# One mask and one split for the whole convolution output, instead of two halves each

## The chip, the cores and the metric

The kernel runs on one core of a Trainium2 chip. The metric is the device time of one execution in microseconds (us). A core has TensorE (PE; its weight loads are shown apart as PEld), VectorE (DVE), ScalarE (ACT), GpSimd (POOL) and SyncE (SP, which here issues all DMAs). They run their own instruction lists side by side and wait for one another through semaphores.

## What is computed

x is 128 x 64 x 1024 (batch, channel, length). Each channel gets a long convolution along the length with a kernel of its own, made from 64 complex modes; input and output are masked by a length for each batch row. The result goes through a linear layer of 1024 x 1024 with bias and a low-rank addition of eight experts, of which the two with the highest router logits are used, and is added to x.

```
u_m    = u * mask
kernel = 2 * real(sum_n C' * exp(dtA * position))      # one per channel
y      = causal_conv(u_m, kernel) + u_m * D
y      = y * mask
base   = y @ W_base.T + b_base
w      = softmax(top 2 of y @ W_router.T)
lora   = sum_e w_e * (y @ A_e.T) @ B_e.T * 2
out    = x + base + lora
```

## The kernel before

The length of 1024 is cut into eight chunks of 128 (NC = 8, HALF = 4). A loop body, called head below, works on one channel i; four heads (j = 0 to 3) make one turn of the loop, 15 turns run in the loop and the last four heads are written out. Products keep the precision of 32 bits by splitting each operand into a high part (rounded, F32R, made on ScalarE) and a low part (the rest, a subtraction on VectorE or GpSimd), and doing three matmuls: high by high, high by low, low by high.

The convolution is blocked. Inside a chunk it is a Toeplitz matmul (`toep`), and from chunk to chunk a state of 128 rows is carried: VectorE multiplies and adds (L722, L730), ScalarE makes the cross terms (L507, L508). `conv` (L939 to L954) writes its result into two PSUM banks, `ps_y[0]` and `ps_y[1]`, one for each half of the chunks.

For each head i + 1 the result of the convolution then passes three steps while TensorE is in head i:
- `mask_y` (L732 to L736) on VectorE: `ym = ps_y * mask_cols`, one instruction for each half, each behind its own half of the convolution.
- `split_y` (L526 to L529) on ScalarE: `y_hi`, one instruction for each half, each behind its own mask.
- `low_y` (L275 to L279): `y_lo = ym - y_hi`, the first half on VectorE, the second on GpSimd, each behind its own half of `y_hi`.

The orders of all engines are written out by hand. VectorE in head i: state steps of i + 1, `split_u` (u_lo, L709), `route` (L747 to L761, ends with hw), both masks, `low_y` of the first half, in heads with j = 2 inside the loop `k_step` 0 (L689, copies the sums of the next group's convolution kernels from PSUM), `split_hw` (hwt_lo, L767), in the same heads `k_step` 1 to 3 (L692, L696, L699), two state steps of i + 2, three output sums (L776). TensorE in head i: `linear` on the first four chunks for the three segments of columns in the order 2, 0, 1, then segment 2 to its end, the convolution of i + 1, the input product of i + 2, and

```
                if j == 2 and t is not None:
                    sum_k(t + 1)
                linear(j, 0, range(HALF, HALF + 2))
                if j == 2 and t is not None:
                    pe.wait_ge(ksum_chain, KSUM_STEPS * (t + 1) + 1)
                turn_hw(i)
```

then the rest of the segments with `lora` (L968 to L973, which waits for hwt_lo). `turn_hw` (L966) transposes hw into PSUM; ScalarE takes its high part (L589, hwt_hi), VectorE the low part. The wait on `ksum_chain` is for L689. The next head's first `linear` is segment 2, whose bank comes free with the first L776.

GpSimd in head i: the low part of the second half of the states of i + 1 (L272), `low_f`, `low_y` of the second half (L278), `add_bias` (L424, adds the bias to x in the slots), the low part of the first half of the states of i + 2, and in heads with j = 0 the next group's tables (L255 to L266). In heads with j = 0 GpSimd's decay (L428) and VectorE's theta (L668) begin the tables.

Of the kernel before, what the change touches and what calls it, by code (L numbers as in the profile page):

```python
# [7 lines left out]
F32 = mybir.dt.float32  # L8
# [3 lines left out]
ALU = mybir.AluOpType  # L12
ACT = mybir.ActivationFunctionType

P = 128
BANK = 512
# [10 lines left out]
def s4d_lora_ffn(nc, x, xt, lengths, prm, skip, w_all, b_base, b2, out):  # L27
# [5 lines left out]
    NC = L // P  # L33
# [3 lines left out]
    HALF = NC // 2  # L37
# [10 lines left out]
    UNROLL = 4  # L48
# [20 lines left out]
    with ExitStack() as ctx:  # L69
        def sb(name, shape, dt=F32):  # L70
            return ctx.enter_context(nc.sbuf_tensor(name, shape, dt))

        def sem(name):
            return ctx.enter_context(nc.semaphore(name))
# [6 lines left out]
        mask_cols = sb("mask_cols", [P, NC, P])  # L81
# [16 lines left out]
        ym = sb("ym", [P, NC, P])  # L98
        y_hi = sb("y_hi", [P, 2, NC, P], F32R)
        y_lo = sb("y_lo", [P, 2, NC, P], F32R)  # L100
        tab = sb("tab", [P, UNROLL, TROW])
        toep = sb("toep", [P, UNROLL, 2, P], F32R)
# [46 lines left out]
        def bank(name):  # L149
            return ctx.enter_context(nc.psum_tensor(name, [P, BANK], F32))  # L150

        ps_base = [bank(f"ps_base{s}") for s in range(3)]
        ps_y = [bank(f"ps_y{s}") for s in range(2)]
        ps_u = [bank(f"ps_u{s}") for s in range(2)]
        ps_h = bank("ps_h")
        k_bank = ps_h[0:2, P:P + GP * P]
# [57 lines left out]
        conv_done = sem("conv_done")  # L214
        y_masked = sem("y_masked")
        y_hi_ready = sem("y_hi_ready")
# [18 lines left out]
        def i_left(i, ahead):  # L235
            return not isinstance(i, int) or i + ahead < H
# [36 lines left out]
                                 ALU.subtract).then_inc(s_lo_ready, 1)  # L273

        def low_y(engine, i, j, half):  # L275
            engine.wait_ge(y_hi_ready, 2 * i + half + 1)
            c = slice(half * HALF, (half + 1) * HALF)
            engine.tensor_tensor(y_lo[:, j % 2, c, :], ym[:, c, :], y_hi[:, j % 2, c, :].bitcast(F32),  # L278
                                 ALU.subtract).then_inc(y_lo_ready[half], 1)  # L279
# [6 lines left out]
        chunked = "p (c n) -> p c n"  # L286
# [181 lines left out]
        def _(act):  # L468
# [54 lines left out]
                    cross_terms(i, j, c)  # L523
                split_state(i, 1)

            def split_y(i, j, half):  # L526
                act.wait_ge(y_masked, 2 * i + half + 1)
                c = slice(half * HALF, (half + 1) * HALF)
                act.activation(y_hi[:, j % 2, c, :], ym[:, c, :], ACT.Copy).then_inc(y_hi_ready, 1)  # L529

            act.wait_ge(const_ready, 1)
            preload(ACT.Sin)
# [31 lines left out]
            split_state(0, 1)  # L564
            act.wait_ge(tab_loaded[1], 16)
            split_gf(1, 1)
            split_y(0, 0, 0)
            split_y(0, 0, 1)
            early_states(1, 1)
            split_u(2, 2, 32)  # L570
            act.wait_ge(tab_loaded[2], 16)
# [2 lines left out]
            def head(i, j, t=None):  # L574
                if i_left(i, 1):
                    late_states(i + 1, j + 1)
                if j == 0 and t is not None:
                    preload(ACT.Sin)
                    group_sincos(t + 1)
                    preload(ACT.Exp)  # L580
                act.wait_ge(below_ready, i + 1)
                act.activation(weight[:], below[:], ACT.Exp).then_inc(weight_ready, 1)  # L582
                if j == 0 and t is not None:
                    group_decay(t + 1)
                if i_left(i, 1):
                    split_y(i + 1, j + 1, 0)
                    split_y(i + 1, j + 1, 1)
                act.wait_ge(hw_turned, i + 1)
                act.activation(hwt_hi[:], ps_h[:, 0:P], ACT.Copy).then_inc(hwt_hi_ready, 1)  # L589
                if i_left(i, 2):  # L590
                    early_states(i + 2, j + 2)
                if i_left(i, 3):
                    loads = 16 * (H // 2) if t is None else 32 * t + 32 + 16 * ((j + 1) // 2)
                    if t is None:
                        loads = 16 * ((i + 3) // 2 + 1)
                    split_u(i + 3, j + 3, loads)
                    turned = 16 * (H // UNROLL) if t is None else 16 * t + 16 + 16 * ((j + 3) // UNROLL)
                    act.wait_ge(tab_loaded[(j + 3) % UNROLL], turned)
                    split_gf(i + 3, j + 3)
# [8 lines left out]
        def _(dve):  # L608
# [120 lines left out]
                dve.wait_ge(cross_ready, (NV - 1) * i + c)  # L729
                dve.tensor_tensor(state[:, c, :], state[:, c, :], cross, ALU.add).then_inc(state_chain, 1)  # L730

            def mask_y(i, half):  # L732
                dve.wait_ge(conv_done, 2 * i + half + 1)
                c = slice(half * HALF, (half + 1) * HALF)
                dve.tensor_tensor(ym[:, c, :], ps_y[half][:].rearrange(chunked, c=HALF),  # L735
                                  mask_cols[:, c, :], ALU.mult).then_inc(y_masked, 1)  # L736

            def route(i):
                done = [0]
# [40 lines left out]
            s = [v[:, 0:HP] for v in small]  # L780
# [99 lines left out]
                                     in1=b2_hi[:].bitcast(F32), op0=ALU.mult, op1=ALU.subtract).then_inc(dve_low, 1)  # L880
            dve.wait_ge(dve_low, DVE_UNITS + 1)
            dve.wait_ge(masks_ready, NC)
            mask_y(0, 0)
            mask_y(0, 1)
            low_y(dve, 0, 0, 0)
            state_step(1, 1, 1)
            state_step(1, 1, 2)
# [1 line left out]
            def head(i, j, t=None):  # L889
                g = None if t is None or j != 0 else t + 1  # L890
                if i_left(i, 1):
                    for c in range(3, NV):
                        state_step(i + 1, j + 1, c, g)
                if g is not None:
                    angle_step(g, 8)
                if i_left(i, 2):
                    split_u(i + 2, j + 2)
                    split_g(i + 2)
                route(i)
                if i_left(i, 1):  # L900
                    mask_y(i + 1, 0)
                    mask_y(i + 1, 1)
                    low_y(dve, i + 1, j + 1, 0)
                if j == 2 and t is not None:
                    k_step(t + 1, 0)
                split_hw(i)
                if j == 2 and t is not None:
                    for n in range(1, K_STEPS):
                        k_step(t + 1, n)
                if i_left(i, 2):  # L910
                    state_step(i + 2, j + 2, 1)
                    state_step(i + 2, j + 2, 2)
                sum_out(i, j, 0)
                sum_out(i, j, 1)
                sum_out(i, j, 2)
# [8 lines left out]
        def _(pe):  # L924
# [14 lines left out]
            def conv(i, j, half):  # L939
                c = slice(half * HALF, (half + 1) * HALF)  # L940
                if half == 0:

                    pe.wait_ge(s_hi_ready, 2 * i + 2)
                for n, (part, u) in enumerate(((0, u_hi), (0, u_lo), (1, u_hi))):
                    pe.matmul(ps_y[half][:], toep[:, j % UNROLL, part, :], u[:, j % 2, c, :],  # L945
                              start=(n == 0), stop=False)
                a, b = (0, HALF - 1) if half == 0 else (HALF - 1, NV)
                if half == 0:
                    pe.wait_ge(f_lo_ready, i + 1)
                pe.wait_ge(s_lo_ready, 2 * i + half + 1)  # L950
                for n, (f, s) in enumerate(((f_hi, s_hi), (f_hi, s_lo), (f_lo, s_hi))):
                    mm = pe.matmul(ps_y[half][:, BANK - (b - a) * P:BANK], f[:, j % 2, :], s[:, a:b, :],  # L952
                                   start=False, stop=(n == 2))
                mm.then_inc(conv_done, 1)  # L954
# [124 lines left out]
```

## Time and profile before

| | |
|---|---|
| median of 3 runs | 1244.97 us (1244.8 to 1245.41) |
| profiled execution | 1245.25 us, span 1243.1 us |
| TensorE granted clock | 1.0 of full speed over the span |
| PE busy | 1185.4 us, 95% |
| DVE busy | 815.8 us, 66% |
| ACT busy | 639.1 us, 51% |
| POOL busy | 545.9 us, 44% |
| L735, masks | 128 instructions, 81.9 us, 680 ns each |
| L529, y_hi | 128 instructions, 78.8 us, 632 ns each |
| L278, y_lo | 64 on VectorE, 44.3 us; 64 on GpSimd, 82.5 us |

The profile is of one execution. Busy time is the time in which an engine had an instruction at work; two neighbours can overlap by some hundredths of a microsecond, so that one is shown to start before the one ahead of it ends. Where the timeline merges neighbours of one kind (x2) its duration runs from the first start to the last end. In brackets behind an instruction stands how long its engine was idle before it, and whom it waited for. The time outside the span is 2.1 us.

### The profile page before, as it was taken

The numbers are of one execution on the slowest core, as the hardware profiler recorded it, in microseconds if no ns is written. First come the engines' busy times: TensorE is split into PE (matmuls) and PEld (weight loads), VectorE is DVE, ScalarE is ACT, GpSimd is POOL, SyncE is SP. The second block draws the span as 40 slices with busy tenths as digits, with TensorE's granted clock in tenths as the row PEclk, the third lists the DMA queues.
The fourth block names the chain that finished last, engine by engine and source line by source line (L and its number), as shares of the span: only waits on it lengthen the run. The fifth ranks groups of instructions, "written<-read, shape, count | busy, mean of one in ns | idle before, by whom it ended". The sixth has DMA issues, their size and how long they took to land.

```text
span 1243.1 us, 22693 instructions
## 1 busy us (share of the span) xinstructions
PE 1185.4 (95%) x6496; PEld 1129.0 (91%) x6496; DVE 815.8 (66%) x2413; ACT 639.1 (51%) x1533; POOL 545.9 (44%) x506
## 2 busy tenths in 40 slices
PE   1599999999999999999999999999999999999998
PEld 0599999999999999999999999999999999999998
DVE  8766667566676666667576676666667576666663
ACT  5564645445464554645455464554645455463450
POOL 1563633535354353633535354353534535354331
PEclk9999999999999999999999999999999999999999
DMA  5433323424323333323423323332323423323310
GB/s 200 172 93 105 114 82 116 131 76 123 118 77 114 123 99 95 118 87 108 131 81 118 118 84 106 123 106 89 121 90 102 131 88 111 118 92 99 123 38 34
DMA packets 65714, 132.16 MB, mean 106 GB/s; under 512 B 6436, under 2 KB 39972, under 8 KB 65700
## 3 DMA queue, kind: packets, MB, share of 16 engines
q1 hardware_dynamic: 65700, 132.00, 33.3%
q8 instruction: 6, 0.10, 0.0%
q14 instruction: 8, 0.07, 0.0%
HBM read 89.80 MB, written 42.17 MB: 106 GB/s over the span
## 4 chain that ended last, share of the span: by engine, by line
PE 88%; DVE 6%; issue 2%; ACT 1%; POOL 1%; DMA 1%; DVEq 0%; ACTq 0%
PE ps_base L959 61%; PE ps_y L945 7%; PE ps_y L952 6%; PE ps_u L935 6%; PE ps_base L971 6%; DVE k_full L692 2%; POOL w_lo L436 1%; PE ps_h L977 1%; PE ps_h L966 1%; ACT ps_y L508 1%; DVE state L730 1%; DVE slots L776 1%; PE ps_h L927 0%; DVE state L722 0%; DVE k_split L696 0%
## 5 line engine op out<-in xcount | busy, mean ns | idle before, releaser
L959 PE MATMUL ps_base<-w_hi,y_hi 128*128 128x388 f32 (+1 forms) x1536 | 531.5, 346 | 12.8 <-DVE slots L776 12.8
L959 PE MATMUL ps_base<-w_lo,y_hi 128*128 128x388 f32 (+1 forms) x1536 | 520.9, 339 | 0.0
L959 PE MATMUL ps_base<-w_hi,y_lo 128*128 128x388 f32 (+1 forms) x1536 | 520.3, 339 | 0.0
L959 PEld LDWEIGHTS ps_base<-w_hi,y_hi 128*128 128x128 f32 x1536 | 289.2, 188 | 27.7 <-issue 23.5
L272 POOL TENSOR_TENSOR s_lo<-state,s_hi 128x512 fp32r<-128x512 f32 x127 | 165.3, 1302 | 303.9 <-ACT s_hi L513 301.6
L959 PEld LDWEIGHTS ps_base<-w_lo,y_hi 128*128 128x128 f32 x1536 | 289.2, 188 | 0.0
L959 PEld LDWEIGHTS ps_base<-w_hi,y_lo 128*128 128x128 f32 x1536 | 288.8, 188 | 0.0
L278 POOL TENSOR_TENSOR y_lo<-ym,y_hi 128x512 fp32r<-128x512 f32 x64 | 82.5, 1289 | 316.7 <-ACT y_hi L529 316.7
L507 ACT ACTIVATE ps_y<-state,tab 64x128 f32<-64x128 f32 x384 | 139.8, 364 | 136.9 <-DVE state L730 133.2
L730 DVE TENSOR_TENSOR state<-state,ps_y 128x128 f32<-128x128 f32 x384 | 110.2, 287 | 152.0 <-ACT ps_y L508 149.9
L529 ACT ACTIVATE y_hi<-ym 128x512 fp32r<-128x512 f32 x128 | 78.8, 632 | 153.4 <-DVE ym L735 153.4
L424 POOL TENSOR_TENSOR slots<-slots,bias_rows 128x1024 f32<-128x1024 f32 x64 | 153.8, 2404 | 0.0
L508 ACT ACTIVATE ps_y<-state,tab 64x128 f32<-64x128 f32 x384 | 142.1, 370 | 4.9
L722 DVE SCALAR_TENSOR_TENSOR state<-state,tab,ps_u 128x128 f32<-128x128 f32 x384 | 132.3, 345 | 10.4 <-ACT state L499 1.3
L776 DVE TENSOR_TENSOR slots<-ps_base,slots 128x388 f32<-128x388 f32 (+1 forms) x192 | 94.9, 509 | 54.2 <-PE ps_base L971 52.9
L945 PE MATMUL ps_y<-u_hi,toep 128*128 128x512 f32 x256 | 101.8, 397 | 13.3 <-ACT s_hi L513 13.3
L582 ACT ACTIVATE weight<-below 128x8 f32<-128x8 f32 x64 | 13.1, 205 | 168.4 <-DVE below L749 168.4
L513 ACT ACTIVATE s_hi<-state 128x384 fp32r<-128x384 f32 (+1 forms) x128 | 74.1, 579 | 48.2 <-DVE state L730 48.2
L747 DVE COPY logit<-ps_base 128x8 f32<-128x8 f32 x64 | 10.6, 166 | 122.5 <-PE ps_base L959 122.5
L709 DVE TENSOR_TENSOR u_lo<-xt_slot,u_hi 128x1024 fp32r<-128x1024 f32 x64 | 84.2, 1315 | 0.2 <-issue 0.2
L735 DVE TENSOR_TENSOR ym<-ps_y,mask_cols 128x512 f32<-128x512 f32 x128 | 81.9, 680 | 2.2 <-PE ps_y L952 2.1
L489 ACT ACTIVATE u_hi<-xt_slot 128x1024 fp32r<-128x1024 f32 x64 | 66.8, 1044 | 0.0
(132 smaller groups left out, 1576.5 us busy)
## 6 DMA issues: line engine op xcount, KB each, us to landing
xt_slot<-in_xt_dram SPq DMA_DIRECT2D x64, 512.0 KB, 3.9
slots<-in_x_dram SPq DMA_DIRECT2D x64, 512.0 KB, 3.4
out_dram<-slots SPq DMA_DIRECT2D x63, 512.0 KB, 2.9
tab_dram<-comb SPq DMA_DIRECT2D x64, 129.5 KB, 2.4
toep<-k_dram SPq DMA_DIRECT2D x64, 128.0 KB, 3.2
tab<-tab_dram SPq DMA_DIRECT2D x63, 129.5 KB, 3.3
slots<-in_w_all_dram SPq DMA_DIRECT2D x8, 580.0 KB, 5.5
ym<-in_b_dram SPq DMA_DIRECT2D x1, 512.0 KB, 9.1
```

The lines of the kernel that those rows point to most:

```text
L272: engine.tensor_tensor(s_lo[:, a:b, :], state[:, a:b, :], s_hi[:, a:b, :].bitcast(F32), ALU.subtract).then_inc(s_lo_ready, 1)
L278: engine.tensor_tensor(y_lo[:, j % 2, c, :], ym[:, c, :], y_hi[:, j % 2, c, :].bitcast(F32), ALU.subtract).then_inc(y_lo_ready[half], 1)
L424: pool.tensor_tensor(x_slot(j), x_slot(j), bias_rows[:], ALU.add).then_inc(x_biased, 1)
L507: act.activation(cross[0:N, :], state[N:P, c - 1, :], ACT.Copy, scale=lam[N:P])
L508: act.activation(cross[N:P, :], state[0:N, c - 1, :], ACT.Copy, scale=lam[0:N]).then_inc(cross_ready, 1)
L709: dve.tensor_tensor(u_lo[:, j % 2, :, :], xt_slot[:, j % 2, :, :], u_hi[:, j % 2, :, :].bitcast(F32), ALU.subtract).then_inc(u_lo_ready, 1)
L722: dve.scalar_tensor_tensor(out=state[:, c, :], in0=state[:, c - 1, :], scalar=tab[:, j % UNROLL, LAM_RE:LAM_RE + 1], in1=v_chunk(c), op0=A ...
L730: dve.tensor_tensor(state[:, c, :], state[:, c, :], cross, ALU.add).then_inc(state_chain, 1)
L735: dve.tensor_tensor(ym[:, c, :], ps_y[half][:].rearrange(chunked, c=HALF), mask_cols[:, c, :], ALU.mult).then_inc(y_masked, 1)
L776: dve.tensor_tensor(x_slot(j)[:, a:b], ps_base[s][:, 0:b - a], x_slot(j)[:, a:b], ALU.add).then_inc(out_ready[s], 1)
L945: pe.matmul(ps_y[half][:], toep[:, j % UNROLL, part, :], u[:, j % 2, c, :], start=(n == 0), stop=False)
L959: mm = pe.matmul(ps_base[s][:, 0:SEG[s + 1] - SEG[s]], y[:, j % 2, c, :], w[:, c, SEG[s]:SEG[s + 1]], start=(c == 0 and n == 0), stop=(c = ...
```

## The change

Both PSUM banks of the convolution are allocated as one tensor, so that one instruction can read across them. VectorE masks all 1024 columns in one instruction, behind both halves of the convolution; ScalarE makes all of `y_hi` in one, behind that mask. `y_masked` and `y_hi_ready` count one for each channel and not two. The two instructions of `low_y` stay as they are, on VectorE and GpSimd, each on half of the columns, but both now wait for the one split. The matmuls and all orders stay.

```diff
--- before.py
+++ after.py
@@ -150,7 +150,8 @@
             return ctx.enter_context(nc.psum_tensor(name, [P, BANK], F32))
 
         ps_base = [bank(f"ps_base{s}") for s in range(3)]
-        ps_y = [bank(f"ps_y{s}") for s in range(2)]
+        ps_y_all = ctx.enter_context(nc.psum_tensor("ps_y", [P, 2 * BANK], F32))
+        ps_y = [ps_y_all[:, s * BANK:(s + 1) * BANK] for s in range(2)]
         ps_u = [bank(f"ps_u{s}") for s in range(2)]
         ps_h = bank("ps_h")
         k_bank = ps_h[0:2, P:P + GP * P]
@@ -273,7 +274,7 @@
                                  ALU.subtract).then_inc(s_lo_ready, 1)
 
         def low_y(engine, i, j, half):
-            engine.wait_ge(y_hi_ready, 2 * i + half + 1)
+            engine.wait_ge(y_hi_ready, i + 1)
             c = slice(half * HALF, (half + 1) * HALF)
             engine.tensor_tensor(y_lo[:, j % 2, c, :], ym[:, c, :], y_hi[:, j % 2, c, :].bitcast(F32),
                                  ALU.subtract).then_inc(y_lo_ready[half], 1)
@@ -523,10 +524,9 @@
                     cross_terms(i, j, c)
                 split_state(i, 1)
 
-            def split_y(i, j, half):
-                act.wait_ge(y_masked, 2 * i + half + 1)
-                c = slice(half * HALF, (half + 1) * HALF)
-                act.activation(y_hi[:, j % 2, c, :], ym[:, c, :], ACT.Copy).then_inc(y_hi_ready, 1)
+            def split_y(i, j):
+                act.wait_ge(y_masked, i + 1)
+                act.activation(y_hi[:, j % 2, :, :], ym[:], ACT.Copy).then_inc(y_hi_ready, 1)
 
             act.wait_ge(const_ready, 1)
             preload(ACT.Sin)
@@ -564,8 +564,7 @@
             split_state(0, 1)
             act.wait_ge(tab_loaded[1], 16)
             split_gf(1, 1)
-            split_y(0, 0, 0)
-            split_y(0, 0, 1)
+            split_y(0, 0)
             early_states(1, 1)
             split_u(2, 2, 32)
             act.wait_ge(tab_loaded[2], 16)
@@ -583,8 +582,7 @@
                 if j == 0 and t is not None:
                     group_decay(t + 1)
                 if i_left(i, 1):
-                    split_y(i + 1, j + 1, 0)
-                    split_y(i + 1, j + 1, 1)
+                    split_y(i + 1, j + 1)
                 act.wait_ge(hw_turned, i + 1)
                 act.activation(hwt_hi[:], ps_h[:, 0:P], ACT.Copy).then_inc(hwt_hi_ready, 1)
                 if i_left(i, 2):
@@ -729,11 +727,10 @@
                 dve.wait_ge(cross_ready, (NV - 1) * i + c)
                 dve.tensor_tensor(state[:, c, :], state[:, c, :], cross, ALU.add).then_inc(state_chain, 1)
 
-            def mask_y(i, half):
-                dve.wait_ge(conv_done, 2 * i + half + 1)
-                c = slice(half * HALF, (half + 1) * HALF)
-                dve.tensor_tensor(ym[:, c, :], ps_y[half][:].rearrange(chunked, c=HALF),
-                                  mask_cols[:, c, :], ALU.mult).then_inc(y_masked, 1)
+            def mask_y(i):
+                dve.wait_ge(conv_done, 2 * i + 2)
+                dve.tensor_tensor(ym[:], ps_y_all[:].rearrange(chunked, c=NC), mask_cols[:],
+                                  ALU.mult).then_inc(y_masked, 1)
 
             def route(i):
                 done = [0]
@@ -880,8 +877,7 @@
                                      in1=b2_hi[:].bitcast(F32), op0=ALU.mult, op1=ALU.subtract).then_inc(dve_low, 1)
             dve.wait_ge(dve_low, DVE_UNITS + 1)
             dve.wait_ge(masks_ready, NC)
-            mask_y(0, 0)
-            mask_y(0, 1)
+            mask_y(0)
             low_y(dve, 0, 0, 0)
             state_step(1, 1, 1)
             state_step(1, 1, 2)
@@ -898,8 +894,7 @@
                     split_g(i + 2)
                 route(i)
                 if i_left(i, 1):
-                    mask_y(i + 1, 0)
-                    mask_y(i + 1, 1)
+                    mask_y(i + 1)
                     low_y(dve, i + 1, j + 1, 0)
                 if j == 2 and t is not None:
                     k_step(t + 1, 0)
@@ -942,7 +937,7 @@
 
                     pe.wait_ge(s_hi_ready, 2 * i + 2)
                 for n, (part, u) in enumerate(((0, u_hi), (0, u_lo), (1, u_hi))):
-                    pe.matmul(ps_y[half][:], toep[:, j % UNROLL, part, :], u[:, j % 2, c, :],
+                    pe.matmul(ps_y[half], toep[:, j % UNROLL, part, :], u[:, j % 2, c, :],
                               start=(n == 0), stop=False)
                 a, b = (0, HALF - 1) if half == 0 else (HALF - 1, NV)
                 if half == 0:
```

## Rows read from the trace of the kernel before

**Rows 1.** The page, part 1: busy us (share of the span) xinstructions of each engine.
```profile
PE 1185.4 (95%) x6496; PEld 1129.0 (91%) x6496; DVE 815.8 (66%) x2413; ACT 639.1 (51%) x1533; POOL 545.9 (44%) x506
```

**Rows 2.** Waits of TensorE, 75 to 1165 us: total, times, longest.
```profile
PE ps_base L959 <- DVE slots L776: 12.8, 15, 0.9
```

**Rows 3.** Timeline, a head with j = 2, 543 to 563 us: start, duration, instruction.
```profile
547.56 0.40 PE L952 MATMUL ps_y<-s_hi,f_lo 128*128 128x512 f32 x1
...
547.95 1.28 DVE L735 TENSOR_TENSOR ym<-ps_y,mask_cols 128x512 f32<-128x512 f32 x2
...
548.67 1.23 ACT L529 ACTIVATE y_hi<-ym 128x512 fp32r<-128x512 f32 x2 [2.53 <-DVE ym L735]
...
549.33 0.69 DVE L278 TENSOR_TENSOR y_lo<-ym,y_hi 128x512 fp32r<-128x512 f32 x1
...
549.94 0.40 DVE L689 COPY k_full<-ps_h 2x256 f32<-2x256 f32 x1
549.97 1.29 POOL L278 TENSOR_TENSOR y_lo<-ym,y_hi 128x512 fp32r<-128x512 f32 x1 [5.50 <-ACT y_hi L529]
...
550.82 0.27 PE L966 MATMUL ps_h<-ident,hw 128*128 128x128 f32 x1
...
551.12 0.28 ACT L589 ACTIVATE hwt_hi<-ps_h 128x128 fp32r<-128x128 f32 x1 [1.23 <-PE ps_h L966]
551.22 2.40 POOL L424 TENSOR_TENSOR slots<-slots,bias_rows 128x1024 f32<-128x1024 f32 x1
...
551.43 0.29 DVE L767 TENSOR_TENSOR hwt_lo<-ps_h,hwt_hi 128x128 fp32r<-128x128 f32 x1 [1.09 <-ACT hwt_hi L589]
...
551.64 1.99 DVE L692 TENSOR_TENSOR k_full<-k_full,d_rows 2x2 f32<-2x2 f32 x1
...
553.98 0.41 DVE L699 TENSOR_TENSOR k_split<-k_full,k_split 2x256 fp32r<-2x256 f32 x1
...
556.64 0.42 PE L959 MATMUL ps_base<-w_hi,y_hi 128*128 128x384 f32 x1 [0.85 <-DVE slots L776]
```

**Rows 4.** Four lines, whole span: count, ns minimum/median/maximum, first and last start.
```profile
L489 ACT ACTIVATE u_hi<-xt_slot x64: 1040/1043/1048, 14.7 to 1187.5; 128x1024 fp32r<-128x1024 f32 x64
...
L692 DVE TENSOR_TENSOR k_full<-k_full,d_rows x16: 150/1995/1996, 23.9 to 1147.4; 2x2 f32<-2x2 f32 x16
...
L709 DVE TENSOR_TENSOR u_lo<-xt_slot,u_hi x64: 1215/1218/3718, 20.9 to 1194.1; 128x1024 fp32r<-128x1024 f32 x64
...
L735 DVE TENSOR_TENSOR ym<-ps_y,mask_cols x128: 678/680/693, 46.7 to 1218.6; 128x512 f32<-128x512 f32 x128
```

**Rows 5.** VectorE beside GpSimd: timeline 575 to 584 us, and L428 over the span.
```profile
575.94 0.43 DVE L668 TENSOR_TENSOR theta<-cur,pos 128x258 f32<-128x258 f32 x1
...
575.99 0.86 POOL L428 TENSOR_TENSOR decay<-cur,pos 128x258 f32<-128x258 f32 x1 [1.31 <-DVE cur L665]
...
580.65 1.22 DVE L709 TENSOR_TENSOR u_lo<-xt_slot,u_hi 128x1024 fp32r<-128x1024 f32 x1
...
581.14 1.88 POOL L272 TENSOR_TENSOR s_lo<-state,s_hi 128x512 fp32r<-128x512 f32 x1 [4.29 <-ACT s_hi L513]
...
L428 POOL TENSOR_TENSOR decay<-cur,pos x16: 623/861/863, 7.5 to 1097.3; 128x258 f32<-128x258 f32 x16
```

**Rows 6.** Timeline, the last head: TensorE stands waiting for hw.
```profile
1234.58 0.35 DVE L761 SCALAR_TENSOR_TENSOR hw<-ps_base,total,gate 128x128 f32<-128x128 f32 x1
...
1235.35 0.28 ACT L589 ACTIVATE hwt_hi<-ps_h 128x128 fp32r<-128x128 f32 x1 [2.31 <-PE ps_h L966]
```

**Rows 7.** Timeline, a head with j = 1, 605 to 609 us.
```profile
605.62 0.69 DVE L278 TENSOR_TENSOR y_lo<-ym,y_hi 128x512 fp32r<-128x512 f32 x1
...
608.45 0.19 PEld L971 LDWEIGHTS ps_base<-b_hi,hwt_hi 128*128 128x128 f32 x1
```

**Rows 8.** Timeline, the same head, earlier.
```profile
599.80 1.28 POOL L272 TENSOR_TENSOR s_lo<-state,s_hi 128x512 fp32r<-128x512 f32 x1
...
603.17 0.19 PEld L952 LDWEIGHTS ps_y<-s_hi,f_hi 128*128 128x128 f32 x1
```

## The prediction, written before the changed kernel was run

> **What bounds the kernel now.** I read the page first. TensorE is busy for 1185.4 us of a span of 1243.1 [rows 1], so a change on VectorE, ScalarE or GpSimd counts only where TensorE waits for one of them. Between 75 and 1165 us the view of waits gives it one such wait: 15 times, up to 0.9 us each and 12.8 us together, before L959, for VectorE's output sum L776 [rows 2]. Fifteen is the number of groups whose kernel tables are made inside the loop: the wait comes once in four heads, at the end of the head with j = 2. So there are two kinds of head. In the 48 others that mask a next convolution (i = 0 to 62 without these 15) TensorE never waits, and the change has slack to eat. In the 15 with j = 2 it has none.
>
> The timeline of one such head [rows 3] shows the order. The convolution's last matmul starts at 547.56 and ends at 547.96. VectorE masks both halves from 547.95, and ScalarE splits them from 548.67 to 549.90. As soon as the first half is split, VectorE takes its low part (549.33) and then copies the kernel sums (L689, 549.94 to 550.34). TensorE's turn of hw (L966) waits for that copy, and starts at 550.82: a slack of under half a microsecond. Then follow hwt_hi (551.12), hwt_lo (551.43) and L692, an addition on 2 x 2 elements that takes 1.99 us. The chain of waits runs through all of these to L776, and TensorE resumes at 556.64, exactly 3.00 us after L692's end at 553.64.
>
> Why L692 takes 2 us decides the case. Its shortest instance takes 0.15 us, the median 1.995 [rows 4]. GpSimd's bias addition (L424) runs from 551.22 to 553.62, and L692 ends 0.02 us behind it [rows 3]. Both read SBUF only, L692 with two inputs. I read it as L692 standing until GpSimd is through. The same shows elsewhere [rows 5]. VectorE's u_lo, with two SBUF inputs, ends at 581.87; GpSimd's s_lo, begun at 581.14 inside it, takes 1.88 and ends at 583.02, 1.15 us after u_lo. And theta on VectorE at 575.94 stretches GpSimd's decay, which starts 0.05 us later, from 0.62 (its minimum) to 0.86, as the median over 16. So whoever starts first keeps the other out, and a lead of 0.05 us is enough.
>
> **The change part by part.** Call T the time at which ScalarE has all of y_hi.
>
> Before, T = 548.67 + 1.23 = 549.90 [rows 3]. After, the mask waits for both halves of the convolution: 547.96 and 0.04 for the release gives 548.00. In the head shown the old first mask starts at 547.95, because VectorE's routing ends then, so the later wait costs 0.05. The duration of a mask over 1024 columns is not in the trace. L278 at 512 columns takes 0.69 and L709 at 1024 takes 1.22 [rows 3, 4], so 512 more columns cost 0.53; on the old mask's 0.68 [rows 4] this makes 1.21. Bounds are 1.07 (twice the slope, nothing fixed) and 1.36 (two old masks in a row). I take 1.21, as L709 has the size and the engine. The mask ends at 549.21, the split starts 0.04 later, and takes 1.04 as L489 does at 1024 columns on ScalarE [rows 4]; its bounds are that and the 1.23 of two halves. T = 549.25 + 1.04 = 550.29, **0.39 later**. One instruction each is saved on the two engines (some 0.07 of mask, 0.19 of split), but the overlap of mask and split is gone, and that is larger.
>
> The low part's first half on VectorE now waits for all of y_hi, not for half. Start T + 0.03 = 550.32, where it was 549.33: **0.99 later**. Behind it in VectorE's queue stand the copy L689, hwt_lo, L692 and the state steps.
> - L689 starts 0.61 behind y_lo [rows 3], so at T + 0.64, and ends with its 0.40 at T + 1.04 = 551.33. TensorE arrives at the turn at 550.82 as before and now stalls. From VectorE's last instruction to hwt_hi, when TensorE stands waiting, it is 1235.35 - 1234.93 = 0.42 [rows 6]. So hwt_hi is at T + 1.46, hwt_lo 0.31 later at T + 1.77, L692 ready 0.21 later at T + 1.98 = 552.27 [rows 3].
> - GpSimd's y_lo, the other half, is freed by the same split at T + 0.07 (549.97 against 549.90 now). VectorE's has started at T + 0.03, and both its inputs lie in SBUF. By the pair of theta and decay GpSimd loses this race. It stands until VectorE's y_lo ends at T + 0.03 + 0.69 = T + 0.72, and ends 1.15 later at T + 1.87. Today the second half starts when the first is nearly done, and nothing is lost. The bias addition overlaps its predecessor by 0.04 (551.22 against 551.26), starts at T + 1.83 and ends 2.40 later at T + 4.23.
> - That start is 0.15 us ahead of L692. L692 therefore stands again, until T + 4.25 = 554.54. Now it ends at 553.64. **Shift 0.90 us.** Behind L692 the row of steps to L776 and L959 is the same, 3.00 us, so TensorE resumes at 557.54, not 556.64.
>
> TensorE's own work does not take over as the limit. After hwt_hi's release at 551.10 it has work until about 556.64 - 0.85 = 555.79 today, 4.69 us; from T + 1.44 = 551.73 that ends at 556.42, before 557.54. Its new stall at the turn, about 0.6 us, lies within the longer stretch and must not be added; the wait for L776 merely grows from 0.85 to about 1.1.
>
> Sum for the loop: 15 x 0.90 = 13.5 us.
>
> The 48 other heads. y_lo on VectorE goes from 605.62 to 606.61 (so T is 606.58 there), ends at 607.30, and hwt_lo, starting 0.08 before that end at the earliest, as the copy does in [rows 3], ends with its 0.29 at 607.51. TensorE loads hwt_hi for lora at 608.45 [rows 7]: 0.9 of slack left, cost 0. The bias addition moves 0.91 later (GpSimd's y_lo ends at T + 1.87 and not at the old T + 1.36, and T is 0.39 later). VectorE's instructions under it read PSUM as one input, as those under it now do, and are not held. The next head's s_lo on GpSimd in the head behind the tables starts at 599.80 and would end at about 602.0; the convolution's load that waits for it is at 603.17 [rows 8]. Cost 0, and 1.1 us would have to be gone before it cost. No DMA is moved in any queue; SP's stores of tables and kernel go out up to 0.9 us later behind the same waits, and the load that follows feeds a head whose start is later by as much or has whole microseconds.
>
> The prologue has one mask too: between 0 and the shift of T, 0.39. I take 0.1, since TensorE waits there for ScalarE's next work. The tail makes no tables: 0.
>
> Sum: 13.5 + 0.1 = 13.6 us. The profiled execution took 1245.25 us (span 1243.1 and 2.1 around it); with 13.6 it is 1258.85. The median of the runs is 0.28 below the profiled one, so I forecast 1244.97 + 13.6 = **1258.6 us**.
>
> The Trainium skill (SBUF — State Buffer, Who interferes with whom) says that a VectorE instruction with two SBUF inputs contends with a GpSimd one that reads SBUF, and that the later one is blocked for the whole of the first. The rows above agree on who waits; they show that the blocked one then needs 1.15 us, not its free 1.29. By full length behind the lock the bias addition would start at T + 1.97, level with L692, and end at T + 4.37, and the sum would be 15 x 1.04 + 0.1 = 15.7.
>
> **The rivals.**
> - *GpSimd wins the race for y_lo.* For it: both are released by the same event, 0.04 apart. Against: theta and decay. GpSimd runs T + 0.07 to T + 1.36; VectorE's y_lo ends some 0.55 later, T + 1.91, its start being done. The copy ends at T + 2.23, the turn is through at T + 2.63 = 552.92, and TensorE's own 4.69 us end at 557.61: 0.97 per head with tables. In the 48 others hwt_lo would end at T + 2.12, with T = 606.58 at 608.70, 0.25 to 0.3 past 608.45: 14 us more. 14.6 + 14 gives about 1273.
> - *The two y_lo do not hold each other.* The bias then ends at T + 3.72, and L692 at T + 3.74 = 554.03. Shift 0.39: 15 x 0.39 + 0.1 = 6, 1251. The same rows speak against it.
> - *L692 slips in ahead of the bias addition.* It needs only 0.15 us. L692 is done, but L699, also with two SBUF inputs (553.98 now), is held in its place. The bias ends at about T + 2.13 + 2.27 = T + 4.40, L699 0.3 later at T + 4.70 = 554.99, now 554.39: 15 x 0.60 = 9, 1254.
> - *Not slower.* All three of L692, L696 and L699 get through before the bias addition holds them. The point is L699's start, T + 1.98 + 0.5 = T + 2.5: the bias would have to come 0.67 us later than I place it. Then the chain frees TensorE about 1.2 sooner than now, its own work ends at 556.42, and 15 x 0.22 = 3.3 us are gained: 1241.7. Only a further hold of GpSimd could do it, and nothing in the timeline offers one.
>
> **How the numbers follow.** The forecast's mechanism: 0.70. GpSimd wins 0.08, no hold 0.05, L692 slips in 0.08, not slower 0.03; 0.06 is for what I have not seen, nearly all of it slower. Faster by over 0.2% (2.5 us, about what a measurement of this kernel can tell from no change) 0.03, within 0.2% 0.02, slower 0.95. Range: mask and split at their upper bounds put T 0.15 + 0.19 later, 15 x 0.34 = 5.1, 1263.7; the lower bound of the mask takes 15 x 0.14 = 2.1 off, and the two smaller cases reach 1254 and 1251. 1251 to 1264 leaves out GpSimd's win and the gain.
>
> **What would show it.** In the changed kernel's heads with j = 2: T 0.39 later relative to the convolution's end; y_lo on GpSimd lengthened from 1.29 to about 1.8; a new wait of TensorE at L966 of 0.4 to 0.6 us, 15 times; L692 at about 1.98, ending with the bias addition; the waits before L959 at about 1.1 each. L966 without that wait would refute the copy's delay; GpSimd's y_lo at 1.29 in all heads the hold; VectorE's y_lo at about 1.9 would show GpSimd's win, and then waits at L971 in the other heads. A new wait of TensorE elsewhere would make the sum too small.

## The result, and the profile after

The changed kernel takes 1259.99 us (median, 1259.67 to 1260.18) against 1245.19 us beside it: ratio 1.0118, 95% interval 1.0101 to 1.0136. That is 14.8 us slower, where 13.6 were forecast. The span is 1258.4 us, 15.3 more than before.

TensorE's waits between 75 and 1180 us, in us: total, times, longest (line numbers are those of the changed kernel):

```profile
PE ps_base L954 <- DVE slots L773: 16.7, 15, 1.1
PE ps_h L961 <- DVE k_full L687: 6.6, 15, 0.4
```

The 15 waits before the next head's first matmul grew from 12.8 us [rows 2] to 16.7, and 15 waits at the turn of hw are new (L961 was L966 before, L690 was L692). The timeline of the head with j = 2 that answers to [rows 3]:

```profile
554.22 0.40 PE L947 MATMUL ps_y<-s_hi,f_lo 128*128 128x512 f32 x1
...
554.65 1.22 DVE L732 TENSOR_TENSOR ym<-ps_y,mask_cols 128x1024 f32<-128x1024 f32 x1
...
555.91 1.06 ACT L529 ACTIVATE y_hi<-ym 128x1024 fp32r<-128x1024 f32 x1 [3.12 <-DVE ym L732]
...
557.00 0.69 DVE L279 TENSOR_TENSOR y_lo<-ym,y_hi 128x512 fp32r<-128x512 f32 x1 [1.12 <-ACT y_hi L529]
557.04 1.78 POOL L279 TENSOR_TENSOR y_lo<-ym,y_hi 128x512 fp32r<-128x512 f32 x1 [5.91 <-ACT y_hi L529]
...
557.61 0.41 DVE L687 COPY k_full<-ps_h 2x256 f32<-2x256 f32 x1
...
558.07 0.33 PE L961 MATMUL ps_h<-ident,hw 128*128 128x128 f32 x1 [0.44 <-DVE k_full L687]
...
558.43 0.28 ACT L587 ACTIVATE hwt_hi<-ps_h 128x128 fp32r<-128x128 f32 x1 [1.47 <-PE ps_h L961]
...
558.74 0.29 DVE L764 TENSOR_TENSOR hwt_lo<-ps_h,hwt_hi 128x128 fp32r<-128x128 f32 x1 [0.73 <-ACT hwt_hi L587]
...
558.78 2.40 POOL L425 TENSOR_TENSOR slots<-slots,bias_rows 128x1024 f32<-128x1024 f32 x1
...
558.95 2.24 DVE L690 TENSOR_TENSOR k_full<-k_full,d_rows 2x2 f32<-2x2 f32 x1
...
561.55 0.41 DVE L697 TENSOR_TENSOR k_split<-k_full,k_split 2x256 fp32r<-2x256 f32 x1
...
564.21 0.41 PE L954 MATMUL ps_base<-w_hi,y_hi 128*128 128x384 f32 x1 [1.11 <-DVE slots L773]
```

Measured from the end of the convolution (547.96 before, 554.62 now), the reader can follow each step. The mask ends at 555.87 and y_hi at 556.97, so T is at 2.35 where it was at 1.94: 0.41 later. VectorE's y_lo starts at 557.00, 0.03 behind T. GpSimd's starts at 557.04 and takes 1.78 instead of 1.29. L687 ends at 558.02, and TensorE's turn at 558.07 has waited 0.44. The bias addition starts at 558.78, T + 1.81, and L690 at 558.95, T + 1.98, behind it; L690 ends 0.01 behind the bias addition. From there to TensorE's next head it is 564.21 - 561.19 = 3.02 us.

Five lines over the whole span (count, ns minimum/median/maximum, first and last start), beside [rows 4]:

```profile
L279 DVE TENSOR_TENSOR y_lo<-ym,y_hi x64: 691/692/694, 52.2 to 1235.3; 128x512 fp32r<-128x512 f32 x64
L279 POOL TENSOR_TENSOR y_lo<-ym,y_hi x64: 1776/1796/1805, 52.3 to 1235.4; 128x512 fp32r<-128x512 f32 x64
...
L690 DVE TENSOR_TENSOR k_full<-k_full,d_rows x16: 151/2244/2252, 23.9 to 1162.0; 2x2 f32<-2x2 f32 x16
...
L732 DVE TENSOR_TENSOR ym<-ps_y,mask_cols x64: 1211/1224/1226, 49.9 to 1233.0; 128x1024 f32<-128x1024 f32 x64
...
L529 ACT ACTIVATE y_hi<-ym x64: 1057/1059/1062, 51.1 to 1234.2; 128x1024 fp32r<-128x1024 f32 x64
```

From the first to the last L690 in the loop (106.64 to 1162.02 us) the 14 groups between take 75.38 us each. The same distance before is 74.47 (104.84 to 1147.37). The difference, **0.92 us a group**, is 13.8 us over 15 groups. I use this period below, as it holds a whole group and nothing of the start.

The rest of the 15.3 us is outside that pattern. In the first head, the chain of work that ended last now runs through the mask:

```profile
65.70 0.20 ACT preloaded L476
65.90 0.11 ACT weight L581
...
66.96 1.22 DVE ym L732
...
68.21 1.07 ACT y_hi L529
...
69.91 0.29 DVE hwt_lo L764
...
70.25 1.14 PE ps_base L966 x6
```

ScalarE loads its function tables here, so the expert weights, hw and with them the mask come late (66.96, and 66.62 before; 0.36 of the shift lies ahead of this head). Before, TensorE's lora product began at 69.14 without a wait. Now it waits 0.6 us for hwt_lo, which stands behind y_lo in VectorE's queue. Up to the next head's first product this head is 0.78 us longer (1.14 between 71.95 and 73.09, less the 0.36).

The 0.36 ahead of this head hides two larger things. Three lines of the changed kernel and, last, one of the kernel before:

```profile
50.83 0.42 PE L930 MATMUL ps_u<-u_hi,g_hi 128*128 128x384 f32 x1
...
51.09 0.34 PE L930 MATMUL ps_u<-u_lo,g_hi 128*128 128x384 f32 x1
...
52.99 0.44 PE L954 MATMUL ps_base<-w_hi,y_hi 128*128 128x384 f32 x1 [1.27 <-DVE y_lo L279]
```

```profile
53.39 0.52 PE L959 MATMUL ps_base<-w_hi,y_lo 128*128 128x384 f32 x1
```

TensorE has a new wait in the prologue: 1.27 us, for VectorE's low part, which now needs the whole of y_hi. But its matmuls got fast sooner. A matmul on 384 columns takes 0.52 up to 53.7 in the kernel before, and 0.34 from 51.09 in the changed one, so TensorE made up most of the wait: its first product on 388 columns starts at 55.19, 0.27 behind the kernel before. In the changed kernel the granted clock is 0.50 from 48.1 to 50.8 (1.2 GHz) and 1.00 (2.4 GHz) later.

When the fast stretch begins differs from trace to trace. In the kernel with the copy first (below), whose prologue is the same, the 0.52 lasts until 57, and the first head's convolution starts at 63.37, not 62.21; there TensorE then finds hwt_lo ready. Take prologue and first head together, from the product behind s_lo (48.11 here, 47.89 before) to the transposition that ends the first head (72.82 and 71.68): 24.7 us here and 23.8 before. The same stretch is 23.1 to 23.8 in the four traces with halves, and 24.2 to 24.9 in the six with both steps fused. So about 0.9 us is this pair's value, other pairs give 0.4 to 1.8, and how it divides between prologue and first head is particular to this execution.

The last head with a mask (i = 62) shows the same:

```profile
1233.02 1.20 DVE ym L732
...
1236.03 0.21 DVE hwt_lo L764
...
1236.29 1.15 PE ps_base L966 x6
```

It has no input product, so TensorE comes to lora 1.2 us sooner than in other heads and finds hwt_lo missing. From the end of the last L690 to the end of the span it is 94.1 us, and 93.7 before: 0.4 us, of which 0.3 lies in this head.

### The profile page after: what moved, and what is told of

Same layout as the page of the kernel before. It is cut to its first block, busy times and chain, and to the rows that moved or that the text cites. A ratio compares the mean times of both kernels' runs of the same rounds, so it can differ in the third digit from the quotient of the medians.

```text
span 1258.4 us, 22445 instructions
## 1 busy us (share of the span) xinstructions
PE 1187.9 (94%) x6496; PEld 1126.7 (90%) x6496; DVE 816.3 (65%) x2349; ACT 628.0 (50%) x1469; POOL 576.9 (46%) x506
## 4 chain that ended last, share of the span: by engine, by line
PE 83%; DVE 10%; ACT 3%; issue 2%; POOL 1%; DMA 1%; DVEq 0%; ACTq 0%
PE ps_base L954 59%; PE ps_y L940 7%; PE ps_y L947 6%; PE ps_base L966 6%; PE ps_u L930 4%; DVE k_full L690 3%; DVE ym L732 2%; ACT y_hi L529 2%; DVE y_lo L279 1%; PE ps_h L961 1%; POOL w_lo L437 1%; DVE state L728 1%; DVE slots L773 1%; ACT ps_y L509 1%; DVE state L720 0%
## 5 line engine op out<-in xcount | busy, mean ns | idle before, releaser
L954 PE MATMUL ps_base<-w_hi,y_hi 128*128 128x388 f32 (+1 forms) x1536 | 530.6, 345 | 17.9 <-DVE slots L773 16.7
L279 POOL TENSOR_TENSOR y_lo<-ym,y_hi 128x512 fp32r<-128x512 f32 x64 | 114.7, 1792 | 333.1 <-ACT y_hi L529 333.1
L529 ACT ACTIVATE y_hi<-ym 128x1024 fp32r<-128x1024 f32 x64 | 67.8, 1059 | 192.0 <-DVE ym L732 192.0
L279 DVE TENSOR_TENSOR y_lo<-ym,y_hi 128x512 fp32r<-128x512 f32 x64 | 44.3, 692 | 72.1 <-ACT y_hi L529 72.1
L732 DVE TENSOR_TENSOR ym<-ps_y,mask_cols 128x1024 f32<-128x1024 f32 x64 | 78.2, 1221 | 3.0 <-PE ps_y L947 3.0
```

Source lines behind the costliest of these rows:

```text
L529: act.activation(y_hi[:, j % 2, :, :], ym[:], ACT.Copy).then_inc(y_hi_ready, 1)
L732: dve.tensor_tensor(ym[:], ps_y_all[:].rearrange(chunked, c=NC), mask_cols[:], ALU.mult).then_inc(y_masked, 1)
L954: mm = pe.matmul(ps_base[s][:, 0:SEG[s + 1] - SEG[s]], y[:, j % 2, c, :], w[:, c, SEG[s]:SEG[s + 1]], start=(c == 0 and n == 0), stop=(c = ...
```

## The experiments

Each edit is against the kernel named. Times are medians. The kernel before ran beside them at 1245.81 us for the first four below, and at 1245.41 for the second run of the halves with the three steps last and for the last kernel; for the four others it was 1245.61.

**One mask, split in halves.** Against the changed kernel:

```diff
-            engine.wait_ge(y_hi_ready, i + 1)
+            engine.wait_ge(y_hi_ready, 2 * i + half + 1)
...
-                act.activation(y_hi[:, j % 2, :, :], ym[:], ACT.Copy).then_inc(y_hi_ready, 1)
+                for half in range(2):
+                    c = slice(half * HALF, (half + 1) * HALF)
+                    act.activation(y_hi[:, j % 2, c, :], ym[:, c, :], ACT.Copy).then_inc(y_hi_ready, 1)
```

> One part of the change: one mask over both banks, but y_hi split in two halves. Theory (the end of y_hi and the first low part behind it set the time, through L692 held by the bias addition): the first half of y_hi is there at 549.21 + 0.04 + 0.63 = 549.88, the second at 550.48, so T is 0.58 later than before; the two y_lo no longer meet, GpSimd's stays at 1.29 us, and the bias addition and L692 end 0.58 later. 15 x 0.58 = 8.7 us and about 1 for the first and last channel: 1255 us, below the changed kernel's 1260. Rival (the whole loss comes from the mask that waits for both halves of the convolution and covers both banks): the time stays at 1260, as the fused split is only one instruction fewer.

Measured: 1253.76 us, ratio 1.0067 (1.005 to 1.0084). Its timeline in a head with j = 2:

```profile
553.22 0.69 DVE L279 TENSOR_TENSOR y_lo<-ym,y_hi 128x512 fp32r<-128x512 f32 x1 [0.70 <-ACT y_hi L531]
...
553.79 1.29 POOL L279 TENSOR_TENSOR y_lo<-ym,y_hi 128x512 fp32r<-128x512 f32 x1 [6.00 <-ACT y_hi L531]
...
555.03 2.40 POOL L425 TENSOR_TENSOR slots<-slots,bias_rows 128x1024 f32<-128x1024 f32 x1
...
555.17 2.27 DVE L692 TENSOR_TENSOR k_full<-k_full,d_rows 2x2 f32<-2x2 f32 x1
```

The two low parts follow each other and do not meet, GpSimd's is at 1.29, and L692 is still held: it starts 0.14 us behind the bias addition and ends with it, at 557.44. The period is 74.97 us (L692 from 105.36 to 1155.00), 0.51 above before, where 0.58 were expected. The time is 1.2 us below the expected 1255, and the rival of 1260 is out. So a little over half of a group's loss is there with the whole mask alone, which no longer overlaps the split.

**Masks in halves, one split.** Against the changed kernel:

```diff
-                act.wait_ge(y_masked, i + 1)
+                act.wait_ge(y_masked, 2 * i + 2)
...
-                dve.wait_ge(conv_done, 2 * i + 2)
-                dve.tensor_tensor(ym[:], ps_y_all[:].rearrange(chunked, c=NC), mask_cols[:],
-                                  ALU.mult).then_inc(y_masked, 1)
+                for half in range(2):
+                    dve.wait_ge(conv_done, 2 * i + half + 1)
+                    c = slice(half * HALF, (half + 1) * HALF)
+                    dve.tensor_tensor(ym[:, c, :], ps_y[half].rearrange(chunked, c=HALF), mask_cols[:, c, :],
+                                      ALU.mult).then_inc(y_masked, 1)
```

> The other part: masks in halves, one split of y_hi over all 1024 columns. Theory: both masks end at 549.23, where the one mask ended at 549.21 by my sum, and from there all is as in the changed kernel: T 0.4 later, GpSimd's y_lo held by VectorE's to 1.78 us, L692 at 2.24. 1260 us. Rival (the mask over both banks is what costs): back to 1245 to 1250.

Measured: 1260.85 us, ratio 1.012 (1.0103 to 1.0137), and a period of 75.40. With the whole split behind both masks, it makes no difference whether the mask is one instruction or two. The first experiment shows what the halved split is worth; this one, that the halved mask is worth nothing without it.

**The changed kernel with the bias addition later on GpSimd:**

```diff
-                    add_bias(i + 1, (j + 1) % UNROLL, loads)
                 if i_left(i, 2):
                     low_states(pool, i + 2, 0)
+                if i_left(i, 1):
+                    add_bias(i + 1, (j + 1) % UNROLL, loads)
```

> The changed kernel, with GpSimd's bias addition behind the low part of the next states, so that it does not run beside L692. Nothing is left out. Theory (L692 is held by GpSimd's bias addition, until that ends): L692 takes 0.15 to 0.2 us, the chain behind it is 2 us shorter, and TensorE has only the stall at the turn of hw left (about 0.6 us in 15 heads): 1260 - 15 x 1.13 = 1243 us. Rival (L692 is slow by itself, because its operand is addressed by a register in the loop): L692 stays at 2 us or more and the time at 1260 - the 0.25 that it grew = 1256 or more.

Measured: 1253.75 us, ratio 1.0066 (1.005 to 1.0083). That is 10.8 us more than expected, but the row for L691 is plain, as the source line's count and durations show, with TensorE's waits behind it:

```profile
L691 DVE TENSOR_TENSOR k_full<-k_full,d_rows x16: 139/139/151, 23.7 to 1155.7; 2x2 f32<-2x2 f32 x16
```

```profile
PE ps_y L948 <- POOL s_lo L273: 9.3, 15, 0.8
PE ps_h L962 <- DVE k_full L688: 6.6, 15, 0.4
```

The same instruction with the same register-addressed operand takes 0.139 us, at its longest 0.151, once no bias addition runs beside it. That settles the rival. The waits for the output sums are gone. In their place there are 15 new ones on GpSimd's s_lo, in the head after the tables:

```profile
596.11 1.02 POOL L273 TENSOR_TENSOR s_lo<-state,s_hi 128x384 fp32r<-128x384 f32 x1 [1.47 <-ACT s_hi L515]
...
597.09 2.41 POOL L425 TENSOR_TENSOR slots<-slots,bias_rows 128x1024 f32<-128x1024 f32 x1
...
606.46 1.35 POOL L273 TENSOR_TENSOR s_lo<-state,s_hi 128x512 fp32r<-128x512 f32 x1
...
607.87 0.50 PE L948 MATMUL ps_y<-s_hi,f_hi 128*128 128x512 f32 x1 [0.59 <-POOL s_lo L273]
```

In the head with tables, GpSimd now adds the bias after s_lo (597.09), then makes the tables without a pause, and the next s_lo ends at 607.81. TensorE stood ready for it 0.59 us earlier.

**The kernel before with the same move.** Same edit.

> The kernel before, with the same move of the bias addition. Theory: L692 0.15 us, the 15 waits of 0.85 us before the next head's first matmul go: 1245.2 - 12.8 = 1232.4 us. The difference between this one and the changed kernel with the same move is then the stall at the turn of hw, 15 x 0.63, and the first and last channel, 1 to 1.4: about 11 us. Rival (L692 slow by itself): 1245.

Measured: 1236.07 us, ratio 0.9923 (0.9906 to 0.9939). The addition on 2 x 2 elements is at 0.14 us; the period is 73.77. The time is 3.7 us above the forecast, and the chain of waits runs through GpSimd's tables and s_lo in the head after the tables, as above: the move costs GpSimd its slack there. Here it is mostly TensorE's weight load that is late, 15 times in the loop, and over the whole span:

```profile
PEld ps_y L953 <- POOL s_lo L272: 12.8, 17, 3.1
```

**The changed kernel with the copy of the sums first:**

```diff
                 if i_left(i, 1):
                     mask_y(i + 1)
-                    low_y(dve, i + 1, j + 1, 0)
                 if j == 2 and t is not None:
                     k_step(t + 1, 0)
+                if i_left(i, 1):
+                    low_y(dve, i + 1, j + 1, 0)
```

> The changed kernel, with VectorE's copy of the kernel sums (L687) ahead of the first half of y_lo, in the gap in which VectorE waits for y_hi. Theory: no wait of TensorE at the turn of hw; hwt_lo is ready 0.6 us earlier, but L692's successor (now L690) then meets GpSimd's y_lo and is held to its end at T + 1.87, and the last of the three, with two SBUF inputs again, is held by the bias addition to its end at about T + 4.3. Its end comes at about T + 4.6, where the changed kernel has it at T + 5.0: 15 x 0.4 = 6 us off, 1254 us. Rival (the stall at the turn sets the loss of the changed kernel): with the stall gone the loss goes, 15 x 0.6 to 15 x 0.9 off, 1246 to 1251 us.

Measured: 1257.52 us, ratio 1.0093 (1.0077 to 1.011). The stall at the turn is gone, and 11.9 us of the loss stay: the waits moved to the end of the head. So it is not the stall at the turn that sets the loss, as the rival had it; the time is also 3.5 us above the forecast.

```profile
PE ps_base L955 <- DVE slots L773: 23.7, 15, 1.6
```

The timeline of one of these heads shows why both were too low:

```profile
556.08 1.79 POOL L279 TENSOR_TENSOR y_lo<-ym,y_hi 128x512 fp32r<-128x512 f32 x1 [5.91 <-ACT y_hi L529]
...
557.33 0.55 DVE L690 TENSOR_TENSOR k_full<-k_full,d_rows 2x2 f32<-2x2 f32 x1
...
557.83 2.39 POOL L425 TENSOR_TENSOR slots<-slots,bias_rows 128x1024 f32<-128x1024 f32 x1
...
557.92 2.45 DVE L694 CAST k_split<-k_full 2x256 fp32r<-2x256 f32 x1
```

L690 is held by GpSimd's y_lo until 557.87 and ends with it. The bias addition then starts at 557.83, and the step behind, the cast L694 with only one SBUF input, starts at 557.92 and takes 2.45 us, where it takes 0.28 elsewhere. It ends 0.15 behind the bias addition. I had thought that only instructions with two SBUF inputs are held. The Trainium skill (SBUF — State Buffer, Who interferes with whom) says that casts and copies can enter modes that use both ports and then contend with GpSimd as well; these rows agree: L690 had ended, and in the kernel with copy first and bias later the same cast takes 0.28 us in all its places (it is L695 there).

```profile
L695 DVE CAST k_split<-k_full x16: 280/282/282, 24.0 to 1147.1; 2x256 fp32r<-2x256 f32 x16
```

**The changed kernel with the three steps last:**

```diff
-                if j == 2 and t is not None:
-                    for n in range(1, K_STEPS):
-                        k_step(t + 1, n)
...
                 sum_out(i, j, 2)
+                if j == 2 and t is not None:
+                    for n in range(1, K_STEPS):
+                        k_step(t + 1, n)
```

> The changed kernel, with VectorE's three steps on the kernel sums behind the head's output sums instead of ahead of the state steps. Theory: they no longer meet the bias addition nor stand ahead of the output sums; the stall at the turn stays: 1243 us, as with the bias addition moved. Rival: the steps delay the next head's state steps and low parts, and the convolution kernels come late to TensorE: 1250 or more.

Measured: 1240.13 us, ratio 0.9955 (0.9939 to 0.9972), period 74.03; 1243 was expected. Only the turn's wait is left:

```profile
PE ps_h L961 <- DVE k_full L687: 6.6, 15, 0.4
```

**The kernel before with the three steps last.** Same edit, run twice.

> The kernel before, with the three steps on the kernel sums behind the output sums. Theory: the 15 waits of 0.85 us before the next head go without any change on GpSimd: 1245.2 - 12.8 = 1232.4 us. Rival: the steps are needed where they are, and TensorE waits for the convolution kernels in the next head: 1240 or more.

> The kernel before with the three steps behind the output sums, a second time, beside the fused version on one chip: 1229.5 us, 1.3 below it.

Measured: 1229.51 us, ratio 0.9868 (0.9852 to 0.9885), and 1229.01 us, ratio 0.9869 (0.9852 to 0.9885). L692 in all its 16 places:

```profile
L692 DVE TENSOR_TENSOR k_full<-k_full,d_rows x16: 140/140/150, 23.9 to 1137.3; 2x2 f32<-2x2 f32 x16
```

TensorE waits nowhere in the loop. The period is 73.37, 1.09 below before, where the waits that went showed 0.85, so the time is 2.9 us below the forecast of 1232.4. The steps are in time for the convolution kernels of the next head.

**The changed kernel with copy first and bias later.**

> The changed kernel with both moves: copy of the kernel sums ahead of y_lo, bias addition behind the next low states. Theory: TensorE waits nowhere in the heads with tables; only the first and the last channel still pay for the later y_hi, 1 to 1.4 us over the kernel before with the bias addition moved: 1234 us. Rival (some other queue carries the later y_hi on): 1238 or more.

Measured: 1243.17 us, ratio 0.9979 (0.997 to 0.9989), so a miss by 9 us, on the side of the rival. The place is the one that the two kernels with the bias addition moved show: 15 waits of TensorE on s_lo, 9.0 us in all. But the period is 74.20, and 73.77 for the halves with the bias moved. So the later y_hi costs 0.43 us a group here. In the head with tables VectorE's state steps stand behind y_lo, and GpSimd's s_lo on three chunks starts 5.65 us behind the mask's start, where it is 5.13 in the halves (592.53 - 586.88 and 587.66 - 582.53); the bias addition, the tables and the next s_lo follow without a pause. With its slack spent, GpSimd carries the delay on.

**The changed kernel with copy first and the three steps last.**

> The changed kernel with the copy of the kernel sums ahead of y_lo and the three steps behind the output sums. Theory: neither the stall at the turn nor the chain through the held steps is left, and GpSimd's order, so the low states, is as in the changed kernel; TensorE pays for the later y_hi only in the first and the last channel, 0.8 + 0.4 us: 1229.5 + 1.3 = 1231 us. Rival (the later y_hi costs in every head, by something that the 15 waits hid): 1234 or more.

Measured: 1229.84 us, ratio 0.9874 (0.9857 to 0.989), against 1229.01 for the halves beside it. The period is 73.38 against 73.37: in the loop the fused version now costs nothing. What is left lies outside the loop, in the prologue and the first and last head. One of its waits, over the whole span:

```profile
PE ps_base L967 <- DVE hwt_lo L764: 0.6, 1, 0.6
```

The two medians are 0.8 us apart and their ratio intervals overlap, so of these two kernels neither is shown to be faster. Both beat the kernel before and the changed one; the order of three small steps was worth more than either form of the mask.

## Why the prediction was right, point by point

The mechanism holds: 13.8 of the 15.3 us of span come from the 15 heads with tables, in the order of events that was forecast, with 13.5 in the sum. What is outside them was sized too low, at 0.1, and there the trace adds some luck.

- **T later by 0.39.** 0.41 from the end of the convolution. The mask over two banks takes 1.22 (1.21 forecast), the split 1.06 (1.04).
- **y_lo on VectorE 0.99 later, on GpSimd held.** 1.01 later from the end of the convolution. VectorE wins by 0.04 us, in all 64 places: GpSimd's y_lo is at 1.776 us at the least, VectorE's at 0.694 at the most. GpSimd's ends 1.13 behind VectorE's (558.82 - 557.69; 1.15 forecast). By the prediction's other sum, with the full 1.29 behind VectorE's, a group would have cost 1.04 us; it cost 0.92. The rivals in which GpSimd wins, or the two do not meet, are out.
- **Turn of hw.** A new wait, 15 times, 0.44 each; the forecast gave 0.4 to 0.6. From the end of the convolution hwt_hi starts 0.65 later (3.81 against 3.16), and 0.63 was in the sum.
- **L692 held by the bias addition again.** Start at T + 1.98 as forecast, bias addition at T + 1.81 (1.83 forecast). That L692 is slow because of the bias addition was inferred from end times in the prediction; the kernels with either one moved show it, at 0.14 us.
- **0.90 us a group.** 0.92 measured. The expected 1.1 for each wait before the next head is 1.11.
- **48 other heads at nothing.** TensorE waits in none of 46 of them; wrong for the first (below) and the last. The step failed that took one ordinary head's slack of 0.9 for all. The head i = 62 has no input product and so 1.2 us less of it: 0.4 us. In the sum this stood as "the tail: 0".
- **The prologue at 0.1.** Its bounds, 0 and the 0.39 of T, missed a wait: there the first half was masked and split long before the second, and TensorE now stands 1.27 us for VectorE's y_lo. That the prologue itself shows only 0.36 hangs on when its matmuls got fast, as above, and not on that bound: it is luck. TensorE resumed at 62.21 and 61.85 before, 0.36 later, of which 0.22 was there at the product behind s_lo (48.11 against 47.89), ahead of anything that the change touches. And the first head pays 0.78, where I counted nothing: its routing waits for ScalarE's function tables, and TensorE reaches lora with no slack. In this pair of traces that head is the largest term that was missing, 0.8 of the 1.7 us by which the span grew more than the sum said; the stretch behind the last L690 is 0.4, the larger period 0.3, and 0.2 arose ahead of the change.
- **What a removed wait gives back.** Not a term of this sum, but of the expectations: 1.09 a group for 0.85 shown. The forecast was safe from it, as both kernels have the wait; that is luck, as nothing in the prediction weighs it.
- **The rival "L692 slips in ahead"** counted on L696, a cast, not being held. The copy-first kernel shows the same cast held for 2.45 us, so that rival's 1254 us was probably too low.

No one experiment changes only whether the two y_lo meet. That part of the shift, 0.51 us on GpSimd, is read from the timeline and not shown by itself; it rests also on the comparison with the kernel that splits in halves, where it is absent (GpSimd's y_lo at 1.29).

## What to carry to other kernels

Fusing two halves saves one instruction's fixed part on each engine and gives up the overlap between the engines. Where the next stage on another engine could start on the first half, count that overlap first: here 0.34 us of busy time saved for each channel (2 x 0.680 - 1.221 and 2 x 0.632 - 1.059), y_hi 0.41 later for it, and twice that behind it. Here an instruction of 2 x 2 elements that took 2 us was waiting for a neighbour on another engine: look for what ends with such an instruction, and move one of the two, before any change that shifts its neighbours. Then ask what the moved one meets in its new place: the bias addition, moved, took GpSimd's slack in the head with tables; the three steps, moved, met nothing.

## What the runs showed of the hardware

- A lead of 0.04 us went to VectorE 64 of 64 times in the changed kernel, when its y_lo and GpSimd's both read SBUF: GpSimd's took 1.776 us at the least, and 1.29 in the kernel before.
- In the copy-first kernel, a VectorE instruction that was already held (L690) went through between two of GpSimd's: it ended at 557.88, where GpSimd's next is shown from 557.83 on. The VectorE instruction behind it, 0.09 us behind GpSimd's start, was held to the end (L694, 2.45 us).
- A wait of TensorE that the profile shows as 0.85 us cost 1.09 us of a group's period (74.47 against 73.37), and one shown as 0.44 cost 0.66 (74.03 against 73.37). I read the other 0.22 to 0.24 us as the cost of stopping and starting again, which no run isolates; in the first head lora's six matmuls took 1.14 us behind a wait and 0.93 without.
- In the prologue of both kernels a matmul on 512 columns takes 0.63 us, at 41 to 45 and again behind 48, and 0.39 later. In the changed kernel the granted clock reads 0.50 (1.2 GHz) from 48.1 to 50.8 and 1.00 (2.4 GHz) behind 51. The kernel before has the same 0.63 with clock rows of 1.00, so there the lengths of the matmuls are the better sign. What decides when the fast stretch begins, no run here shows.
